# A recurrence's first layer directly behind the routing, ahead of the shared part and the experts

## The diff under test

The recurrence is cut into its first layer and the rest. The first layer stands directly behind the routing on every engine; the shared part and the experts wait until it is done, and the other two layers follow the experts. GpSimd runs five sends, then the reciprocal roots of the first layer, then the other sends. The fetches move: three ahead of the second layer's roots, 21 behind them, the last eight behind the third layer's. The semaphore of the fetches is split in two, one for each of a row's two experts, and the products with the second expert's weights move behind the third layer's candidates. The experts' buffers move by 2,048 elements per partition, so that the recurrence's input stays whole beside them; the small tiles of the recurrence get a place of their own.

```diff
@@ sends and fetches
             pool.indirect_dma_start(
                 out=rows_in[layer], ...
+            yield
...
-                        .then_inc(rows_back[layer], 16)
+                        .then_inc(first_rows_back if k == 0 else second_rows_back, 16)
                     yield
@@ gating
         def gate_first_vector(dve, step, layer):
-            dve.wait_ge(rows_back[layer], 16 * TILES * (1 if layer == 0 else 2))
+            dve.wait_ge(first_rows_back, 16 * TILES * (layer + 1))
...
         def gate_second_vector(dve, step, layer):
...
+            if layer > 0:
+                dve.wait_ge(second_rows_back, 16 * TILES * layer)
             other = xn[:, :, :] if layer == 0 else rows[:, 1, :, :]
@@ TensorE
-        def gru_tensor(pe):
+        def gru_pass_tensor(pe, l):
...
+        def gru_rest_tensor(pe):
             pe.wait_ge(f2_out, 4 + 12)
-            with pe.Fori(0, 3) as l:
...
+            with pe.Fori(1, 3) as l:
+                gru_pass_tensor(pe, l)
@@ VectorE
-        def gru_vector(dve, step):
-            dve.wait_ge(gru_out, BATCH)
-            with step.loop(2, 3 * BATCH) as l:
-                gru_pass_vector(dve, step, l)
-            gru_pass_vector(dve, step, 2)
+        def gru_rest_vector(dve, step):
+            gru_pass_vector(dve, step, 1, last=False)
+            gru_pass_vector(dve, step, 2, last=True)
             gate_silu_vector(dve, step, 2)
...
                 dve.tensor_tensor(centred[:, b, :], centred[:, b, :], banks[:, 4 + b, :], ALU.mult).then_inc(gru_normed, 1)
-            if last:
-                gate_second_vector(dve, step, 2)
...
                     .then_inc(gru_cand, 1)
             if last:
+                gate_second_vector(dve, step, 2)
                 gate_sum_vector(dve, 2)
@@ ScalarE
-        def gru_scalar(act):
-            with act.Fori(0, 3) as l:
...
+        def gru_rest_scalar(act):
+            act.wait_ge(rows_stored[2], 16 * 12)
+            with act.Fori(1, 3) as l:
+                gru_pass_scalar(act, l)
             gate_scalar(act, 2)
@@ GpSimd
-        def gru_gpsimd(pool, step):
...
+        def gru_rstds_gpsimd(pool, l):
+            for b in range(BATCH):
+                pool.wait_ge(gru_var_eps, BATCH * l + b + 1)
+                pool.tensor_tensor(gru_rstds[:, b, :], gru_vars[:, b, :], minus_half[:, 0:BT], ALU.pow)\
+                    .then_inc(gru_rstd, 1)
+
+        def gru_first_gpsimd(pool, step, sends):
+            gru_weights_gpsimd(pool, step, 0)
+            for _ in range(5):
+                next(sends)
+            gru_rstds_gpsimd(pool, 0)
+            for _ in sends:
+                pass
+
+        def gru_rest_gpsimd(pool, step):
             fetches = fetch_rows(pool, 2, 12)
...
+            pool.wait_ge(gru_cand, BATCH)
+            gru_weights_gpsimd(pool, step, 1)
+            for _ in range(3):
+                next(fetches)
+            gru_rstds_gpsimd(pool, 1)
+            for _ in range(21):
+                next(fetches)
+            pool.wait_ge(gru_cand, BATCH * 2)
+            gru_weights_gpsimd(pool, step, 2)
+            gru_rstds_gpsimd(pool, 2)
+            for _ in fetches:
+                pass
@@ buffers, and the waits of the shared part and the experts' loads
-        gru_w = gr("gru_w", [P, 2, P])
+        gr_small = Region(15 * 1024, LATE)
+        gru_w = gr_small("gru_w", [P, 2, P])
...
-        f2 = Region(0, LATE)
+        f2 = Region(2 * 1024, 15 * 1024)
...
         def shared_tensor(pe):
             pe.wait_ge(f2_weights, 16 * 6)
+            pe.wait_ge(gru_out, 2 * BATCH)
...
         def experts2_sync(sp):
             sp.wait_ge(rows_sent[2], 16 * TILES * 2)
+            sp.wait_ge(gru_out, 2 * BATCH)
@@ the engines' programs (ScalarE and TensorE in the same way)
             norm_gpsimd(pool, 2)
-            send_rows(pool, 2)
-            gru_weights_gpsimd(pool, step, 0)
+            gru_first_gpsimd(pool, step, send_rows(pool, 2))
             experts2_gpsimd(pool)
-            gru_gpsimd(pool, step)
+            gru_rest_gpsimd(pool, step)
...
             routing_vector(dve, step, 2)
+            gru_input_vector(dve)
+            dve.wait_ge(gru_out, BATCH)
+            gru_pass_vector(dve, step, 0, last=False)
             shared_vector(dve, step)
-            gru_input_vector(dve)
             experts2_vector(dve, step)
-            gru_vector(dve, step)
+            gru_rest_vector(dve, step)
```

More of the change, by code:

```diff
@@ L788, in build @@
         rows_sent = [sem(f"rows_sent{n}") for n in range(3)]
-        rows_back = [sem(f"rows_back{n}") for n in range(3)]
+        first_rows_back = sem("first_rows_back")
+        second_rows_back = sem("second_rows_back")
         rows_stored = [sem(f"rows_stored{n}") for n in range(3)]
@@ L1818, in build @@
         cand = gr("cand", [P, BATCH, SEQ])
-        gru_w = gr("gru_w", [P, 2, P])
-        gru_p = gr("gru_p", [P, 5])
-        gru_vars = gr("gru_vars", [P, BATCH, BT])
-        gru_rstds = gr("gru_rstds", [P, BATCH, BT])
+        gr_small = Region(15 * 1024, LATE)
+        gru_w = gr_small("gru_w", [P, 2, P])
+        gru_p = gr_small("gru_p", [P, 5])
+        gru_vars = gr_small("gru_vars", [P, BATCH, BT])
+        gru_rstds = gr_small("gru_rstds", [P, BATCH, BT])
         gru_all = Region(LATE)("gru_all", [P, 3, 2 * P + 4])
@@ L1841, in build @@
         gru_copied = sem("gru_copied")
-        def gru_tensor(pe):
-            pe.wait_ge(f2_out, 4 + 12)
-            with pe.Fori(0, 3) as l:
[L1847 to L1868, removed]
@@ new lines, in gru_pass_tensor @@
+        def gru_pass_tensor(pe, l):
+            for b in range(BATCH):
+                pe.wait_ge(gru_out, BATCH * l + b + 1)
+                pe.matmul(banks[:, b, :], inv_d[:, :], gru_in[:, b, :], start=True, stop=True).then_inc(gru_mean, 1)
+            for b in range(BATCH):
+                pe.wait_ge(gru_squared, BATCH * l + b + 1)
+                for t in range(BT):
+                    ins = pe.matmul(banks[:, 4 + b, t:t + 1], spread[:, b, t * P:(t + 1) * P], inv_d[:, 0:1],
+                                    start=True, stop=True)
+                ins.then_inc(gru_var, 1)
+            for b in range(BATCH):
+                pe.wait_ge(gru_rstd, BATCH * l + b + 1)
+                for t in range(BT):
+                    ins = pe.matmul(banks[:, 4 + b, t * P:(t + 1) * P], bcast(gru_rstds[:, b, t:t + 1], (P, P)), C["ident"],
+                                    start=True, stop=True)
+                ins.then_inc(gru_spread, 1)
+            pe.wait_ge(gru_set, l + 1)
+            for b in range(BATCH):
+                pe.wait_ge(gru_affine, BATCH * l + b + 1)
+                pe.matmul(banks[:, b, :], gru_w[:, 0, :], centred[:, b, :], start=True, stop=True)
+                pe.matmul(banks[:, 4 + b, :], gru_w[:, 1, :], centred[:, b, :], start=True, stop=True).then_inc(gru_gates, 1)
@@ L1880, in gru_input_vector, with gru_pass_vector @@
                 dve.tensor_copy(gru_in[:, b, :], xnT[:, b * SEQ:(b + 1) * SEQ]).then_inc(gru_out, 1)
-        def gru_vector(dve, step):
-            dve.wait_ge(gru_out, BATCH)
-            with step.loop(2, 3 * BATCH) as l:
-                gru_pass_vector(dve, step, l)
-            gru_pass_vector(dve, step, 2)
+        def gru_rest_vector(dve, step):
+            gru_pass_vector(dve, step, 1, last=False)
+            gru_pass_vector(dve, step, 2, last=True)
             gate_silu_vector(dve, step, 2)
-        def gru_pass_vector(dve, step, l):
-            last = isinstance(l, int)
+        def gru_pass_vector(dve, step, l, last):
             for b in range(BATCH):
@@ L1921, in gru_s, with gru_pass_scalar @@
             return banks[:, b, :].rearrange("p (t d) -> p t d", d=D), gru_copied, b + 1
-        def gru_scalar(act):
-            with act.Fori(0, 3) as l:
[L1925 to L1939, removed]
+        def gru_pass_scalar(act, l):
+            for b in range(BATCH):
+                act.wait_ge(gru_centred, BATCH * l + b + 1)
+                act.activation(spread[:, b, :], centred[:, b, :], ACT.Square).then_inc(gru_squared, 1)
+            act.wait_ge(gru_set, l + 1)
+            for b in range(BATCH):
+                act.wait_ge(gru_normed, BATCH * l + b + 1)
+                act.activation(centred[:, b, :], centred[:, b, :], ACT.Identity, bias=gru_p[:, 1:2], scale=gru_p[:, 0:1])\
+                    .then_inc(gru_affine, 1)
+            for b in range(BATCH):
+                act.wait_ge(gru_gates, BATCH * l + b + 1)
+                act.activation(z_gate[:, b, :], banks[:, b, :], ACT.Sigmoid, bias=gru_p[:, 2:3])
+                act.activation(keep_gate[:, b, :], banks[:, b, :], ACT.Sigmoid, bias=gru_p[:, 4:5], scale=-1.0)
+                act.activation(hid_sig[:, b, :], banks[:, 4 + b, :], ACT.Sigmoid, bias=gru_p[:, 3:4]).then_inc(gru_sig, 1)
+        def gru_rest_scalar(act):
+            act.wait_ge(rows_stored[2], 16 * 12)
+            with act.Fori(1, 3) as l:
+                gru_pass_scalar(act, l)
```

(21 more changed lines are left out.)

## The computation

```python
xn = _layernorm(x)
s = L2_attn(xn)        # the recurrence, three layers
g = _silu(L2_ffn(xn))  # shared part + 16 experts, 2 per row
x = x + s * g

# the recurrence
for l in range(3):
    y = layernorm(inp, ln_gamma[l], ln_beta[l])
    gate, hidden = split(y @ W[l] + b[l], 2)
    # h_t = (1 - z_t) h_(t-1) + z_t g(hidden_t), z = sigmoid(gate), h_0 = 0.5
    inp = mingru_scan(gate, hidden, 0.5) + inp

# the experts and the shared part
top_w, top_i = top_k(softmax(xn @ router_w.T), 2)      # weights then divided by their sum
expert_out = sum over the two of w * ((silu(xn @ Wg) * (xn @ Wu)) @ Wd)
shared = sigmoid(xn @ shared_gate_w) * ((silu(xn @ Sg) * (xn @ Su)) @ Sd)
out = expert_out + shared
```

## Where the time went without the edit

| | before |
|---|---|
| time, median of 3 runs | 1035.44 us (1035.26 to 1037.04) |
| profiled execution: time, span | 1037.08 us, 1035.4 us |
| TensorE matmul busy | 771.9 us (75%) |
| VectorE busy | 649.3 us (63%) |
| ScalarE busy | 429.3 us (41%) |
| GpSimd busy | 313.2 us (30%) |
| chain that ended last, by engine | PE 54%, DVE 23%, issue 8%, POOL 5%, ACT 5%, DMA 3% |

### One profiled run, no edit

One profiled execution on the slowest core, in us unless ns is written; L12 is line 12 of the kernel. 1 busy time (PEld: TensorE's weight loads), 2 busy tenths in 40 slices (PEclk: granted clock), 3 DMA queues, 4 the chain that ended last, 5 costly groups with the idle time before them and its releaser, 6 DMA issues.

```text
span 1035.4 us, 18648 instructions
## 1 busy us (share of the span) xinstructions
PE 771.9 (75%) x6144; PEld 519.6 (50%) x6145; DVE 649.3 (63%) x1119; ACT 429.3 (41%) x938; POOL 313.2 (30%) x454
## 2 busy tenths in 40 slices
PE   3868877345097888999975556879753799999984
PEld 3446444243057887555545336756332565555432
DVE  3612566767672434788754642455787878888678
ACT  3312222151025464676755103342344117777653
POOL 2511444425710102454201471176512021111001
PEclk9889999757668989999985777995675959999998
DMA  9944000002740301333150014220420362222001
GB/s 337 326 134 128 16 13 13 13 16 76 261 99 22 99 22 43 80 81 80 43 113 0 31 51 140 68 65 25 111 79 16 146 170 57 56 55 55 3 0 41
DMA packets 73457, 82.42 MB, mean 80 GB/s; under 512 B 11200, under 2 KB 57024, under 8 KB 73152
## 3 DMA queue, kind: packets, MB, share of 16 engines
q1 hardware_dynamic: 65888, 64.22, 21.5%
q0 software_dynamic: 7520, 17.58, 5.8%
HBM read 47.30 MB, written 34.08 MB: 79 GB/s over the span
## 4 chain that ended last, share of the span: by engine, by line
PE 54%; DVE 23%; issue 8%; POOL 5%; ACT 5%; DMA 3%; ACTq 1%; SPq 1%; DVEq 0%; POOLq 0%
PE banks L1389 7%; PE banks L1342 6%; PE banks L1314 5%; POOL rows_in L803 4%; PE banks L1718 4%; PE banks L1725 3%; PE banks L628 2%; PE banks L889 2%; PE banks L1319 2%; PE banks L373 2%; PE banks L1861 2%; PE banks L1364 2%; PE banks L1854 2%; PE banks L2160 2%; DVE arena L1916 1%
## 5 line engine op out<-in xcount | busy, mean ns | idle before, releaser
L1505 DVE TENSOR_REDUCE arena<-banks 128x1 f32<-128x384 f32 (+3 forms) x352 | 206.1, 637 | 53.2 <-PE banks L1322 50.0
L1599 ACT ACTIVATE arena<-banks 128x512 f32<-128x512 f32 x320 | 177.0, 598 | 82.2 <-PE banks L1364 73.2
L1314 PE MATMUL banks<-arena 56*128 56x384 bf16 (+3 forms) x512 | 134.4, 328 | 28.1 <-DMA arena<-k_rows 26.0
L1342 PE MATMUL banks<-arena 56*128 56x384 bf16 (+3 forms) x512 | 121.5, 308 | 8.3 <-ACT arena L1599 5.6
L803 POOL DMA_INDIRECT rows_in<-xn,slots x80 | 83.7, 1046 | 78.6 <-DVE slots L756 38.9
L1319 PE MATMUL banks<-masks 64*128 64x128 bf16 (+2 forms) x352 | 92.3, 262 | 0.0
L813 POOL DMA_INDIRECT arena<-rows_out,slots x80 | 82.1, 1027 | 22.4 <-issue 22.1
L1389 PE MATMUL banks<-arena 128*18 128x512 f32 (+3 forms) x1024 | 88.4, 440 | 0.0
L1364 PE MATMUL banks<-masks 64*128 64x256 bf16 (+1 forms) x320 | 80.6, 252 | 0.0
L1342 PEld LDWEIGHTS banks<-arena 56*128 56x128 bf16 x512 | 42.0, 94 | 67.0 <-ACT arena L1599 50.5
L1322 PE MATMUL banks<-masks 64*128 64x64 bf16 (+2 forms) x352 | 75.2, 214 | 0.0
(11 more groups left out here) (292 smaller groups left out, 1694.2 us busy)
## 6 DMA issues: line engine op xcount, KB each, us to landing
arena<-q_rows SPq DMA_DIRECT2D x32, 224.0 KB
arena<-k_rows SPq DMA_DIRECT2D x32, 224.0 KB
rows_out<-arena POOLq DMA_DIRECT2D x22, 256.0 KB, 3.1
arena<-in_L_ffn_W SPq DMA_DIRECT2D x16, 256.0 KB, 3.2
rows_in<-zeros SPq DMA_DIRECT2D x1, 3072.0 KB, 18.4
q_rows<-arena SPq DMA_DIRECT2D x8, 384.0 KB, 2.4
k_rows<-arena SPq DMA_DIRECT2D x8, 384.0 KB, 3.6
arena<-rows_in SPq DMA_DIRECT2D x12, 256.0 KB, 3.2
```

Source lines behind the costliest of these rows:

```text
L1314: pe.matmul(banks[:, bank, g * length:(g + 1) * length], stack_q[rows_at, h, qt * P:(qt + 1) * P], stack_k[rows_at, h, 0:length], start=(g ...
L1342: pe.matmul(banks[:, bank, col:col + SEQ - kt * P], stack_k[rows_at, h, kt * P:(kt + 1) * P], stack_q[rows_at, h, kt * P:SEQ], start=start ...
L1505: dve.tensor_reduce(neg_max[:, st.t % 2, first:first + heads, qt], banks[:, bank, 0:heads * length].rearrange("p (g l) -> p g l", g=heads) ...
L1599: act.activation(to, scores, ACT.Exp).then_inc(at_exp, 1)
```

## On the chip

New time over old: 1.0078, so slower.

| | before | after |
|---|---|---|
| time, median | 1035.53 us (14 runs, 1033.44 to 1037.19) | 1042.33 us (14 runs, 1038.73 to 1050.19) |
| ratio after / before | | 1.0078, 95% interval 1.0055 to 1.0102 |
| profiled execution: time, span | 1037.08, 1035.4 us | 1047.77, 1046.1 us |
| chain that ended last | PE 54%, DVE 23%, issue 8%, POOL 5% | PE 55%, DVE 22%, issue 6%, ACT 6%, POOL 3% |

The change made the kernel slower by 0.78%, 6.8 us, where +2.3 us was forecast. The engines' busy times are the same (PE 771.6 us, DVE 649.8, POOL 312.8), so the time went into waits. Six of the 14 executions of the changed kernel, the profiled one among them, took 1047.3 to 1050.2 us and the other eight 1038.7 to 1043.1, so the two profiles differ by 10.7 us where the medians differ by 6.8.

The account below looks back on a forecast made before the run. GpSimd's sends, which held the stretch before, no longer matter; layer one, shared part and experts follow in turn. Experts -3.2, layer two +1.0, gating products +4.0, late weights and fetches +0.5 sum to +2.3: 1037.7 us, range 1033 to 1042.

Parts of the forecast that it names:

- The hole hides layer one: Routing's end to experts' end: layer one behind the sends, shared part after it; experts end at 704.1 against 707.3, gain 3.2 us.
- Cold start of layer one: Layer one, from about 582.7: 2 us added to 33.7 because TensorE has been idle; it ends near 618.4.
- The shared part, 37.4 us from a cold start: Between layer one and the experts: 29.9 us plus about 7.5 for the front of a round, ending at 655.8.
- Layer two late by GpSimd's weights and three fetches: Behind the experts: weight copies and three 1.28 us fetches delay the reciprocal roots about 3 us; 36.7 against 35.7, +1.0.
- Layer three, +4.0 for the gating products and +0.5 for late weights and fetches: Layer three: gating products ahead of the scans cost 4 us more; late weights and the last eight fetches may add 0.5.
- The late stages unchanged: Stages behind layer three, attention included: the prediction's sum holds no term for them.
- forecast of "slower": Whole kernel: +2.3 us, slightly slower; chance 0.48 slower, 0.28 within 0.2%, 0.24 faster by over 0.2%.
- The strongest rival: Whole kernel: cold starts cost nothing and the shared part fits in 34 us, giving 1032.3 us; no chance of its own.

## Review

### Why the direction was right and the size wrong

The main cause: with the first recurrent layer put into the hole behind the routing, the shared part runs exposed behind it, and TensorE reads the 16 expert numbers for the experts' first pass, and enters their loop, only when the shared part is over. That pause of 6.4 us, in which no matmul runs, was not on the chain before: there TensorE waited 10.8 us for the experts' rows anyway, and the reading lay inside that wait. With the two preparations (the release of the row loads and the reading) moved ahead of the shared part the pause was gone: from the routing's end to the experts' end it took 119.9 us instead of 128.5, and the kernel took 1029.7 us instead of 1042.3. The rest of these 12.6 us is not explained. The second cause is the gating products in the third layer: moved alone, on the kernel before, they lengthened the layer by 4.1 us behind its spread of the reciprocal roots and made the kernel slower by 0.39% (1039.25 us).

Point by point:

- *The hole hides layer one, and the shared part comes out of it; the experts then end 3.2 us earlier.* Here the forecast failed, in sign too: they ended 3.5 us later than layer one had ended before (710.8 against 707.3), 6.7 us behind the forecast of 704.1. Three terms were mis-sized: layer one by 3.1, the shared part by -2.2, and the way through the experts by 5.8 us. The experts were to take 0.5 us less than their 48.8, with their rows already loaded; from the shared part's last product they took 54.1, the pause of 6.4 and 47.7. The rows were not loaded early, since TensorE's own program releases the loads behind the shared part. But that alone was not it: with the loads released early, the pause stayed at 6.1 us. The forecast priced an engine's instructions and put at nothing what its sequencer does between them.
- *Cold start of layer one, 2 us.* It was 5.1: from its start at 582.7 the layer took 38.8 us, where 33.7 and 2 had been put. A table load of ScalarE for the sigmoid, 1.28 us, also fell onto its chain. The first eight matmuls took 6.5 us behind 10.2 us of idle time, and the layer's clock was 0.67. With extra matmuls in that idle time the layer took 34.8 us from the routing's end instead of 39.2, at 0.80. The Trainium skill ("TensorE: Matmul & The Clock Gate", section "What's actually happening") says that the throttled state is the default and that activity releases it; the trace agrees, by the 0.67 behind idle time and the 0.80 behind matmuls.
- *The shared part, 37.4 us from a cold start.* It took 35.2; this miss, 2.2 us, went the other way and hid a part of the others.
- *Layer two late by GpSimd's weights and three fetches, +1.0.* It was +0.9 us, in part by luck: the spread of the reciprocal roots began only 1.5 us later, not 3, and was itself 0.6 us shorter (5.73 against 6.34).
- *Layer three, +4.0 for the gating products and +0.5 for late weights and fetches.* It was +3.6. The mechanism of the +4.0 was right, and so was its size: VectorE's wait for the sigmoids is left empty, the products stand ahead of the scans, and from the end of the spread the layer took 27.5 us instead of 23.5. The late weights and fetches cost nothing: the spread began 8.7 us after the layer's start in both kernels.
- *The late stages unchanged.* In the profiled execution the attention took 2.9 us more at a clock of 0.92 against 0.95. It was not forecast, and what sets this clock stays open.

So the forecast of "slower" came true through layers two and three, while the step in front of the experts, forecast to gain, lost. The strongest rival, that cold starts cost nothing and the shared part fits in 34 us, did not come about.

Whether filling the hole pays is less clear. With the shared part left directly behind the routing and layer one behind it, still ahead of the experts, the kernel took 1031.7 us, 0.3% less than before. But from the routing's end on its profile is only 1.8 us shorter than that of the kernel before (451.3 against 453.1); the other 3.6 us between the two profiles lie ahead of it, where nothing was changed.

### What to carry to other kernels

When two stages change places, list for each engine what stood between them besides instructions with a duration: semaphore increments that release another queue, register reads, loop entries, a table load. Work that cost nothing in a wait costs its full length when the wait moves away, and it can often go in ahead of the stage that now covers it. And an operation that fills a wait in a chain (here the gating products) is priced by the wait that it leaves empty, not by its own length alone.

### What was not expected of the hardware

Reading 16 values from SBUF into TensorE's registers, with the entry of a loop, held the engine for 6.1 us behind the shared part's last product, with the rows loaded and nothing in the profile's rows but "issue"; between the later passes of the experts the same reading shows as about 4.2 us ("4.19 <-issue"). The Trainium skill ("Runtime: NRT & Kernel Launch", section "Instruction fetch mechanics") gives about 200 ns for one register's load from HBM; an estimate from it is 3.2 us for 16, below both numbers measured here, which are for loads from SBUF and hold the loop's branch too.

This pause of TensorE cost more than its length: without its 6.4 us the experts that followed were 2.0 us shorter, their clock 0.93 instead of 0.89. The first 16 transposes then ran in 1.97 us at a granted clock of 1.00, the upper of its two levels (2.4 GHz), and behind the pause in 3.67 us at 0.50, the lower one (1.2 GHz).
